# Second norm of a transformer block: its late half moved one gate block on, its first half summed in column halves, and the order of the last down passes

## What was changed

Three parts. The second norm's sum for token half 1 (`sum_squares_cut` on TensorE, `root2(1)` and `cut_h2(1)` on ScalarE, `scale_h2(1)` and `rest_h2(1)` on VectorE) stands behind gate block 5 in place of 4. For token half 0, the residual of feature group 1, its square, the sum of the two groups and the matmul with ones are each done in two halves of 256 columns, with their own semaphores. In the final down blocks, the pass with the activation's low part comes third instead of second, and the wait for the low part stands before that pass alone; the first two passes wait for the high part.

```diff
--- before.py
+++ after.py
@@ -165,7 +165,7 @@
         g_full, g_free, u_full, u_free = sem("g_full"), sem("g_free"), sem("u_full"), sem("u_free")
         acth_ready, actl_ready = sem("acth_ready"), sem("actl_ready")
         down0_done, down_done, lastdown_done = sem("down0_done"), sem("down_done"), sem("lastdown_done")
-        ypart_ready = sem("ypart_ready")
+        ypart_ready, x2part_ready, sq2part_ready = sem("ypart_ready"), sem("x2part_ready"), sem("sq2part_ready")
         y_ready, stored = sem("y_ready"), sem("stored")
 
         def toks(b, n=1):
@@ -192,6 +192,8 @@
             return x_bank[1] if b % 2 else v_bank
 
         half_heads = [slice(0, RG // 2), slice(RG // 2, RG)]
+
+        column_halves = [slice(0, HT // 2), slice(HT // 2, HT)]
 
         def gate_chunk(i):
             return 1 + 3 * (i // 2)
@@ -365,8 +367,10 @@
 
             def sum_squares():
                 pe.wait_ge(x2_ready, 1)
-                pe.wait_ge(sq2sum_ready, 1)
-                pe.matmul(x_bank[0][:, :], ones[:, :], square2[:, 0, :], start=True, stop=True).then_inc(ss2_done, 1)
+                for n, c in enumerate(column_halves):
+                    pe.wait_ge(sq2sum_ready, n + 1)
+                    mm = pe.matmul(x_bank[0][:, c], ones[:, :], square2[:, 0, c], start=True, stop=True)
+                mm.then_inc(ss2_done, 1)
 
             def sum_squares_cut():
                 pe.wait_ge(onesr_ready, 1)
@@ -423,10 +427,12 @@
                         n = h * IT + i
                         chunk = gate_chunk(i) + 2
                         pe.wait_ge(wl_ready, chunk)
+                        pe.wait_ge(acth_ready, n + 1)
+                        r = slice(i % 2 * D + m * P, i % 2 * D + (m + 1) * P)
+                        pe.matmul(dst[:, cols], w_h[:, chunk, r], act_h[:, n % 3, cols], start=m == 1 and i == IT - 2, stop=False)
+                        pe.matmul(dst[:, cols], w_l[:, chunk, r], act_h[:, n % 3, cols], start=False, stop=False)
                         pe.wait_ge(actl_ready, n + 1)
-                        r = slice(i % 2 * D + m * P, i % 2 * D + (m + 1) * P)
-                        mm = three_pass(dst[:, cols], w_h[:, chunk, r], w_l[:, chunk, r], act_h[:, n % 3, cols],
-                                        act_l[:, n % 3, cols], first=m == 1 and i == IT - 2, last=i == IT - 1)
+                        mm = pe.matmul(dst[:, cols], w_h[:, chunk, r], act_l[:, n % 3, cols], start=False, stop=i == IT - 1)
                     mm.then_inc(lastdown_done, 1)
 
             pe.wait_ge(ones_ready, 1)
@@ -487,7 +493,7 @@
                         gate_up(h, i)
                     if i >= 2:
                         down(h, i - 2, IT if h == 0 else IT - 2)
-                    if h == 0 and i == 4:
+                    if h == 0 and i == 5:
                         sum_squares_cut()
                 if h == 0:
                     down(h, IT - 2)
@@ -569,6 +575,11 @@
                 else:
                     act_e.wait_ge(x2_ready, m + 1)
                 nc.scalar.activation(square2[:, m, :], x[:, m, half(h)], ACT.Square).then_inc(sq2_ready, 1)
+
+            def square_x2_halves():
+                for n, c in enumerate(column_halves):
+                    act_e.wait_ge((x2part_ready, x2_ready)[n], (1, KT)[n])
+                    nc.scalar.activation(square2[:, 1, c], x[:, 1, c], ACT.Square).then_inc((sq2part_ready, sq2_ready)[n], 1)
 
             def root2(h):
                 act_e.wait_ge(ss2_done, h + 1)
@@ -621,7 +632,7 @@
             cut_wqkv()
             for s in range(B):
                 if s == B - 2:
-                    square_x2(0, 1)
+                    square_x2_halves()
                 exps(s)
                 if s == B - 2:
                     root2(0)
@@ -652,9 +663,9 @@
                         square_x2(1, 1)
                         act_e.wait_ge(ones_ready, 1)
                         copy(ones_r[:, :], ones[:, :]).then_inc(onesr_ready, 1)
-                        act_e.wait_ge(sq2sum_ready, 2)
+                        act_e.wait_ge(sq2sum_ready, 3)
                         copy(square_h[:, :], square2[:, 0, :]).then_inc(sq2h_ready, 1)
-                    if h == 0 and i == 4:
+                    if h == 0 and i == 5:
                         root2(1)
                         cut_h2(1)
 
@@ -828,7 +839,9 @@
             rotate(2)
             for s in range(B):
                 if s == B - 2:
-                    residual1(0, 1)
+                    dve.wait_ge(wo_done, KT)
+                    for n, c in enumerate(column_halves):
+                        ve.tensor_tensor(x[:, 1, c], x_bank[1][:, c], x[:, 1, c], ALU.add).then_inc((x2part_ready, x2_ready)[n], 1)
                     norm_ctx(s - 2)
                 if s + 1 < B:
                     maxima(s + 1)
@@ -920,6 +933,12 @@
                     gp.tensor_tensor(h2[:, k, :].rearrange("p (b t) -> p b t", b=HB), x[:, k, half(h)].rearrange("p (b t) -> p b t", b=HB),
                                      gain2[:, k, HB * h:HB * (h + 1)].unsqueeze(2).to_broadcast([P, HB, S]),
                                      ALU.mult).then_inc(xg2_ready, 1)
+
+            def add_squares2_halves():
+                pool.wait_ge(sq2_ready, 1)
+                for n, c in enumerate(column_halves):
+                    pool.wait_ge((sq2part_ready, sq2_ready)[n], (1, KT)[n])
+                    gp.tensor_tensor(square2[:, 0, c], square2[:, 0, c], square2[:, 1, c], ALU.add).then_inc(sq2sum_ready, 1)
 
             def add_squares2(h):
                 pool.wait_ge(sq2_ready, KT * (h + 1))
@@ -951,7 +970,7 @@
                 if s == B - 2:
                     pool.wait_ge(gain2_ready, KT)
                     gain_x2(0, (0,))
-                    add_squares2(0)
+                    add_squares2_halves()
                 cut_top(s + 1)
                 if s == 0:
                     rest_wqkv()
```

## The computation

```python
def ada_rms(x, t, w, tw):
    n = x * jax.lax.rsqrt(jnp.mean(jnp.square(x), axis=-1, keepdims=True) + EPS)
    return n * (w * (1.0 + t @ tw.T))[:, None, :]
...
h = ada_rms(x, time_emb, ln1_w, ln1_tw)
...
x = res + ctx @ Wo.T
res = x
h = ada_rms(x, time_emb, ln2_w, ln2_tw)
mlp = jax.nn.silu(h @ Wg.T) * (h @ Wu.T) @ Wd.T
return res + mlp
```

## Baseline

| what | before |
|---|---|
| median of 3 runs | 123.85 us (123.66 to 124.47) |
| the profiled execution's own time | 123.96 us |
| its span in the profile | 122.2 us |
| TensorE matmuls (PE) busy | 115.4 us, 94% of the span |
| VectorE (DVE) busy | 76.6 us, 63% |
| ScalarE (ACT) busy | 58.4 us, 48% |
| GpSimd (POOL) busy | 48.6 us, 40% |
| granted TensorE clock, mean | 0.999 of full speed |

### Profiler output for the unedited kernel

One profiled execution on the slowest core, in us unless ns is written; L12 is line 12 of the kernel. 1 busy time (PEld: TensorE's weight loads), 2 busy tenths in 40 slices (PEclk: granted clock), 3 DMA queues, 4 the chain that ended last, 5 costly groups with the idle time before them and its releaser, 6 DMA issues.

```text
span 122.2 us, 2238 instructions
## 1 busy us (share of the span) xinstructions
PE 115.4 (94%) x828; PEld 90.0 (74%) x828; DVE 76.6 (63%) x157; ACT 58.4 (48%) x113; POOL 48.6 (40%) x68
## 2 busy tenths in 40 slices
PE   6978999999999898999999699999999999999991
PEld 6966686877778545888888488888788888888870
DVE  2879976878984728399900877764366453255281
ACT  4396676787778759994133688310111101110100
POOL 1033779696676682999999700000000000000000
PEclk9999999999999999999999999999999999999999
DMA  3899990000000000000000000000400000000004
GB/s 56 235 305 387 390 372 28 3 5 0 3 5 0 5 0 3 0 0 5 0 0 0 0 0 0 0 0 5 172 0 0 0 0 0 0 3 0 0 5 172
DMA packets 5211, 6.59 MB, mean 54 GB/s; under 512 B 720, under 2 KB 3152, under 8 KB 5200
## 3 DMA queue, kind: packets, MB, share of 16 engines
q1 hardware_dynamic: 5056, 6.44, 15.6%
q10 hardware_dynamic: 144, 0.00, 0.1%
HBM read 5.40 MB, written 1.05 MB: 53 GB/s over the span
## 4 chain that ended last, share of the span: by engine, by line
PE 65%; POOL 19%; DVE 5%; ACT 4%; issue 4%; POOLq 1%; DVEq 0%; ACTq 0%
POOL w_l L889 10%; PE r_banks L234 8%; PE r_banks L233 8%; PE r_banks L232 8%; PE x_bank L232 6%; PE x_bank L234 6%; PE x_bank L233 6%; PE r_banks L314 4%; PE r_banks L245 3%; PE y_bank L297 3%; POOL square L926 2%; POOL h_l L910 2%; PE x_bank L286 2%; PE r_banks L329 2%; POOL h L920 2%
## 5 line engine op out<-in xcount | busy, mean ns | idle before, releaser
L775 DVE TENSOR_TENSOR act<-r_banks,gate 128x512 f32<-128x512 f32 x16 | 11.0, 688 | 25.5 <-PE r_banks L234 22.7
L592 ACT ACTIVATE gate<-r_banks 128x512 f32<-128x512 f32 x16 | 9.3, 596 | 31.7 <-PE r_banks L234 25.2
L234 PE MATMUL r_banks<-h_h,w_l 128*128 128x512 f32 x60 | 23.9, 398 | 0.0
L232 PE MATMUL r_banks<-h_h,w_h 128*128 128x512 f32 x60 | 23.7, 394 | 0.0
L233 PE MATMUL r_banks<-h_l,w_h 128*128 128x512 f32 x60 | 23.6, 394 | 0.0
L889 POOL TENSOR_TENSOR w_l<-w_s,w_h 128x512 fp32r<-128x512 f32 x12 | 16.5, 1398 | 2.8 <-DVE h_l L766 2.8
L779 DVE TENSOR_TENSOR act_l<-act,act_h 128x512 fp32r<-128x512 f32 x16 | 13.4, 841 | 0.5
L233 PEld LDWEIGHTS r_banks<-h_l,w_h 128*128 128x128 f32 x60 | 11.3, 188 | 2.9
L234 PEld LDWEIGHTS r_banks<-h_h,w_l 128*128 128x128 f32 x60 | 11.3, 188 | 2.7
L232 PEld LDWEIGHTS r_banks<-h_h,w_h 128*128 128x128 f32 x60 | 11.3, 188 | 2.7
L234 PE MATMUL x_bank<-act_h,w_l 128*128 128x512 f32 x30 | 11.9, 398 | 0.0
(11 more groups left out here) (153 smaller groups left out, 214.7 us busy)
## 6 DMA issues: line engine op xcount, KB each, us to landing
w_s<-in_weights SPq DMA_DIRECT2D x13, 256.0 KB, 6.4
x<-in_x_t SPq DMA_DIRECT2D x3, 256.0 KB, 5.3
out_t<-x SPq DMA_DIRECT2D x3, 256.0 KB, 2.3
tw_s<-in_tw SPq DMA_DIRECT2D x2, 256.0 KB, 3.9
wqkv_s<-in_wqkv SPq DMA_DIRECT2D x1, 320.0 KB, 4.6
x<-in_x_t SPq DMA_DIRECT2D x2, 128.0 KB, 2.6
out_t<-x SPq DMA_DIRECT2D x2, 128.0 KB, 1.9
ident<-in_consts SPq DMA_DIRECT2D x1, 64.0 KB, 4.6
```

Of the source, the lines that this page charges most:

```text
L232: pe.matmul(dst, wh, xh, start=first, stop=False)
L234: return pe.matmul(dst, wl, xh, start=False, stop=last)
L592: nc.scalar.activation(gate[:, n % 2, :], r_banks[:, n % 2, :], ACT.Silu).then_inc(g_free, 1)
L775: ve.tensor_tensor(act[:, n % 2, :], r_banks[:, 2 + n % 2, :], gate[:, n % 2, :], ALU.mult).then_inc(u_free, 1)
```

## Forecast, written ahead of the run

TensorE was taken to set the time where the change acts; -0.3 (late sum, net), -0.5 (halves) and -0.1 (last down) made -0.9 us, so 122.9 us, range 122.1 to 123.7.

## Measured

New time over old: 0.9958, so close to no change.

| what | before | after |
|---|---|---|
| median time | 124.02 us (123.41 to 124.68, 20 runs) | 123.41 us (122.88 to 125.65, 20 runs) |
| ratio | | 0.9958, 95% interval 0.9941 to 0.9976 |
| profiled execution, its own time | 123.96 us | 123.25 us |
| its span | 122.2 us | 121.3 us |
| TensorE matmuls busy | 115.4 us | 115.2 us |

The change makes the kernel 0.42% faster, 0.5 us (0.3 to 0.7 by the interval); 0.9 us was forecast. The ratio is that of the fast runs alone, without one slow run of the changed kernel (125.65 us, over 1.5% above its fastest). The time is inside the range, the gain is about half of what was summed.

A forecast was written before the change was run, and what follows sets the result against it.

The forecast's parts named there:

- the gap of 1.1 us at the sum: TensorE, before the second norm's late sum: placing the sum one gate block later removes the gap, -1.2 us with slow start.
- its slow start: TensorE at the late sum: about 0.1 us lost besides the 1.1 us gap, counted within the -1.2 us.
- 0.9 us of it would come back in down blocks 6 and 7: First half's MLP: the norm's chain begins 3.0 us later, so these blocks together wait about 0.9 us.
- The norm's chain itself did not lengthen, which was feared: Slower case: later norm chain lengthens, down blocks wait over 2 us, halves gain nothing, 124.6 us; chance of slower 0.04.
- The net of the two: Late sum of token half 1: gap removed, -1.2 us, less about 0.9 us of waits, net -0.3 us.
- the column halves of the first half's sum: Entry into the MLP: the first sum overlaps the second GpSimd add, -0.5 us, carried on through root, exponentials and cut.
- the pass with the activation's low part, taken third in the last down: Last down: TensorE starts about 0.13 us late for the low part; taking it third saves that, -0.1 us.
- the sum of these terms: Whole kernel: -0.3 - 0.5 - 0.1 = -0.9 us, taken as the gain in time, giving 122.9 us.

## Looking back

### Where the prediction was right and where it failed

The main cause of the measured outcome, 0.5 us less where 0.9 was forecast: the gap of TensorE at the second norm's late sum (that of token half 1, moved behind gate block 5) went, and most of its 1.2 us came back as waits in front of down blocks 6 and 7, the last two of the first half's MLP, because the norm's chain through ScalarE and VectorE started 2.6 us later. Moving the same sum only 1.4 us earlier in TensorE's order, with nothing else changed, removed both waits and took the time from 123.4 to 122.8 us (ratios to the kernel before 0.9958 and 0.9905). With the first half's sum in column halves (0.4 us) and the last down's new order (0.2 us) the change shortens the work by 0.85 us in the trace. About 0.2 us of that is lost behind the last instruction, which the forecast did not count.

Point by point:

- That the gap of 1.1 us at the sum and its slow start would go was right: the sum now starts 0.23 us behind the matmul ahead of it.
- That 0.9 us of it would come back in down blocks 6 and 7 was right in mechanism and size: 0.9 us in the changed kernel, and again where the sum was moved and nothing else. The norm's chain itself did not lengthen, which was feared: from the logarithm to the next Silu it takes 5.95 us, before 5.93. The net of the two was forecast at 0.3 and is 0.27 us (the second half starts 0.66 us earlier, less 0.39 us by which TensorE was already ahead).
- That the column halves of the first half's sum would save 0.5 us, carried through to the MLP, was too large. The MLP's first gate matmul starts 0.55 us earlier, but 0.39 us is left. VectorE's first scaling pass took 1.14 us instead of 0.69, since it now meets a GpSimd subtraction that before ended 0.04 us after it began. With the halves alone, without the move, only 0.1 us was left at the second half's start: GpSimd's work on the way to the late sum starts only 0.16 us earlier (48.08 instead of 48.24), so TensorE waits longer at the gap.
- That the pass with the activation's low part, taken third in the last down, saves 0.1 us was a little small: 0.13 us of wait and 0.08 us of slow start went. From the second half's first gate to the last matmul the changed kernel needs 33.52 us, before 33.72. That this miss and the one on the halves cancel (0.6 us forecast for both, 0.59 in the trace) is luck.
- The step that failed is the last one, that the sum of these terms is the gain in time: what lies outside the span was put at no change, without a reason. The terms add up to 0.86 us in the trace against 0.9 forecast, but the time fell by 0.5 (0.3 to 0.7). The time outside the span rose from 1.81 to 1.98 us in the median. In the changed program a 16 KB instruction transfer starts at 122.2 us, behind the last store, and the time ends with it (123.25 us, the transfer 123.48 from the span's start); in the program before it ran at 118.4, under the last matmuls. With the sum moved and nothing else it cost more: the span was 0.3 to 0.45 us shorter and the kernel 0.4% slower, with 2.75 us outside. Sixteen idle matmuls at the end of TensorE's stream put that transfer back inside the span, brought the 2.75 to 1.80 us and the time from 124.52 to 123.93 us, level with the kernel before.

That VectorE's slow pass is due to GpSimd is read from the times: it started at 44.87 us, GpSimd's subtraction ended at 45.46, and 1.14 us is that wait of 0.59 plus most of a pass. Three other VectorE passes of this kind (two inputs in SBUF, the on-chip memory, 128x512) began under a GpSimd operation in the changed kernel. They took 1.11, 1.67 and 1.67 us, and all four ended 0.55 or 0.56 us behind the end of that operation; the other 20 took 0.68 to 0.69 us. Seven VectorE passes of the same size with one input in PSUM, the memory of the matmul results, also ran beside GpSimd operations, and these took 0.68 to 0.69 us as well. The Trainium skill, SBUF — State Buffer, section "SBUF: two separate sides", says that a VectorE operation with two SBUF inputs and a GpSimd operation that reads SBUF share a port pair, and that the one that starts later is blocked for the whole instruction of the other. The trace agrees with that, 1.14 us beside 0.69, in which passes are held up and which are not. No run moved the GpSimd work away to test it.

What is left open: the terms less the 0.2 us make 0.65 us, inside the measured 0.3 to 0.7. Why the kernel with the sum moved and nothing else, whose TensorE stream is as long as before's, gets its last instructions so much later was not found. That idle matmuls on TensorE move the transfer shows that it depends on TensorE's stream, not what sets the moment. No run removed the 0.2 us alone: the changed kernel with the 16 idle matmuls was not faster than without (123.46 and 123.41 us). Its time outside the span fell by 0.2 us, but its last three stores took 0.5 us longer to issue, with the transfer now among them.

### What to carry to other kernels

Moving a dependent chain later to close a gap moves all that queues behind the chain on the other engines; work out when the first block that needs those engines wants its data, and move the chain no further than the gap asks. Here the place right behind gate block 5 closed the gap and caused no wait, and 6 matmuls further on it cost 0.9 us in waits. Differences of half a per cent should be read from a common point in the trace, and the time less the span should be looked at beside the span: it is not a constant of the kernel.

### What the runs showed of the hardware

The end of a program can wait for its own instructions. The time outside the span was 1.8 us for the program before in most runs, 1.76 to 2.58 for the changed one, and 1.77 to 3.11 with the sum moved and nothing else, which differs from before only in order; it went with a 16 KB transfer on the instruction queue that fell ahead of the last store or behind it. The Trainium skill, Runtime: NRT & Kernel Launch, section "Instruction fetch mechanics", says that an engine's sequencer refills its instructions in blocks of 16 KiB by its own DMA queue, and that the cost of crossing a block is mostly hidden. The size agrees with the trace (0.10 MB in 6 packets); at the end of this program the cost was not hidden, 0.2 us in the changed kernel and 0.9 us with the sum moved and nothing else. Nor is it free inside the span: a store whose issue overlapped such a transfer, the second of its token half, ended its issue 0.37 or 0.38 us behind the transfer's end in all six cases.

Between the attention's scores matmuls near 40 us and the last matmul, two executions of the same program agreed to 0.02 us, while the way to the scores varied by 0.7 us over eight traces.
